# Inverse norms by one power on GpSimd, probabilities turned in pairs of slots, new step orders, and a last feed-forward in two token parts

## The edit

The inverse norm becomes one instruction on GpSimd, a power of -0.5 of the floored sum of squares (128x16), in the even slots; the Ln, the Exp and the four instructions of the refining step are gone, and the factor 0.5 leaves the rotary tables. The probabilities of two slots are turned by four transposes into one whole PSUM bank in the odd slots, and ScalarE copies them out with one instruction of 128x512 in the even slots. The orders of steps inside the slots change on VectorE, TensorE, ScalarE and GpSimd. The feed-forward of the last turn leaves the slots and is done behind them in two token parts, of 384 and 128 tokens, in PSUM banks of its own, with the second product of the turn before and the tails of the first three batches put between; the last batch's output is stored in two parts.

```diff
-    for at_cos, at_sin, s in ((C_COS_Q, C_SIN_Q, 0.5 * QK_SCALE * scale), (C_COS_K, C_SIN_K, 0.5 / scale)):
+    for at_cos, at_sin, s in ((C_COS_Q, C_SIN_Q, QK_SCALE * scale), (C_COS_K, C_SIN_K, 1.0 / scale)):
...
-            return it - lag if 0 <= nominal - lag < TURNS else None
+            return it - lag if 0 <= nominal - lag < TURNS - 1 else None
...
+        LAST = ((0, 3 * P), (3 * P, TOKENS))
+        last_in, last_std = sin_part[:, 0, :], sin_part[:, 1, :]
+        last_mid, last_gate_sb = squares[:, 0, :], rotated[0:HID_MAX, 0:3, :]
...
-            def refine(step, pair, n):
-                done = 3 * pair + step
-                if step == 0:
-                    pool.wait_ge(seed_ready, pair + 1)
-                    pool.tensor_tensor(correction[:, n, :], seed[:, n, :], seed[:, n, :], ALU.mult
-                                       ).then_inc(correction_ready, 1)
-                if step == 1:
-                    pool.wait_ge(correction_ready, done)
-                    pool.tensor_tensor(correction[:, n, :], correction[:, n, :], norm2_floored[:, n, :], ALU.mult
-                                       ).then_inc(correction_ready, 1)
-                if step == 2:
-                    pool.wait_ge(correction_ready, done)
-                    pool.tensor_tensor(correction[:, n, :], threes[:, :], correction[:, n, :], ALU.subtract
-                                       ).then_inc(correction_ready, 1)
-                if step == 3:
-                    pool.wait_ge(correction_ready, done)
-                    pool.tensor_tensor(twice_inv_norm[:, n, :], seed[:, n, :], correction[:, n, :], ALU.mult
-                                       ).then_inc(inv_norm_ready, 1)
...
             def normed_probs(it, nominal, u, s, K):
                 if in_body(nominal, u, s, WEIGH):
                     G, g = K - WEIGH, (s - WEIGH) % SLOTS
                     pool.wait_ge(inv_sum_ready, G + 1)
-                    after(pool, pT_ready, G - 3)
+                    after(pool, pT_ready, (G - 4) // DUO + 1)
...
-            def inverse_norms(it, nominal, u, s, step):
-                if in_body(nominal, u, s, SCALE):
-                    refine(step, 8 * it + 2 * u + (s - SCALE) // 2, (s - SCALE) // 2 % 2)
+            def inverse_norms(it, nominal, u, s):
+                if in_body(nominal, u, s, 2):
+                    pair, n = 8 * it + 2 * u + (s - 2) // 2, (s - 2) // 2 % 2
+                    pool.wait_ge(floored_ready, pair + 1)
+                    pool.tensor_tensor(inv_norm[:, n, :], norm2_floored[:, n, :], minus_half[:, :], ALU.pow
+                                       ).then_inc(inv_norm_ready, 1)
...
                 normed_probs(it, nominal, u, s, K)
                 normed_chunk(it, nominal, u, s, K)
+                inverse_norms(it, nominal, u, s)
             def odd_slot(it, nominal, u, s, K):
                 normed_probs(it, nominal, u, s, K)
-                inverse_norms(it, nominal, u, s, 0)
-                inverse_norms(it, nominal, u, s, 1)
                 if s == 1:
                     next_low(it, nominal, u)
                 if (u, s) == (2, 1):
                     next_weights_low(it, nominal, 0)
+                if (u, s) == (1, 3):
+                    next_tables(it, nominal)
+                normed_chunk(it, nominal, u, s, K)
                 if (u, s) == (2, 3):
                     next_weights_low(it, nominal, 1)
-                inverse_norms(it, nominal, u, s, 2)
-                if (u, s) == (1, 3):
-                    next_tables(it, nominal)
-                inverse_norms(it, nominal, u, s, 3)
-                normed_chunk(it, nominal, u, s, K)
...
                 if in_body(nominal, u, s, KEEP_P):
-                    act.wait_ge(pT_ready, K - KEEP_P + 1)
+                    act.wait_ge(pT_ready, (K - KEEP_P) // DUO + 1)
                     after(act, o_ready, duos(it, u, s, KEEP_P) - 1)
-                    act.copy(probs_T[:, (s - KEEP_P) % 4, :, :],
-                             ps[:, PS_PT, 0:2 * P].rearrange("p (j q) -> p j q", j=2)).then_inc(pT_kept, 1)
+                    act.copy(probs_T[:, s:s + DUO, :, :],
+                             ps[:, PS_PT, :].rearrange("p (a j q) -> p a j q", a=DUO, j=2)).then_inc(pT_kept, 1)
...
-            def log_norms(it, nominal, u, s):
-                if in_body(nominal, u, s, 2):
-                    pair, n = 8 * it + 2 * u + (s - 2) // 2, (s - 2) // 2 % 2
-                    act.wait_ge(floored_ready, pair + 1)
-                    act.activation(log_norm2[:, n, :], norm2_floored[:, n, :], ACT.Ln, scale=LOG_SCALE,
-                                   bias=log_bias[:, :]).then_inc(log_ready, 1)
-            def seed_norms(it, nominal, u, s):
-                if in_body(nominal, u, s, 2):
-                    pair, n = 8 * it + 2 * u + (s - 2) // 2, (s - 2) // 2 % 2
-                    act.wait_ge(log_ready, pair + 1)
-                    act.activation(seed[:, n, :], log_norm2[:, n, :], ACT.Exp, bias=log_shift[:, :], scale=-0.5
-                                   ).then_inc(seed_ready, 1)
...
-                values_out(it, nominal, u, s)
-                log_norms(it, nominal, u, s)
                 if t1 is not None and (u, s) == (3, 2):
                     std_seed(t1)
+                values_out(it, nominal, u, s)
                 square_chunk(it, nominal, u, s, K)
-                seed_norms(it, nominal, u, s)
             def odd_slot(it, nominal, u, s, K, t1, t2):
-                turned_probs(it, nominal, u, s, K)
...
+                largest(it, nominal, u, s, K)
                 if t2 is not None and (u, s) == (0, 0):
                     normed_input(t2)
-                largest(it, nominal, u, s, K)
+                sine_products(it, nominal, u, s, K)
                 norm_sums(it, nominal, u, s, K)
                 if t2 is not None and (u, s) == (1, 0):
                     hidden(t2, 0)
-                sine_products(it, nominal, u, s, K)
-                norm_floor(it, nominal, u, s, K)
+                if t2 is not None and (u, s) == (0, 0):
+                    gate(t2, 0)
                 if t2 is not None and (u, s) == (1, 0):
                     hidden(t2, 1)
                 cosine_product(it, nominal, u, s, K)
-                if t2 is not None and (u, s) == (0, 0):
-                    gate(t2, 0)
                 inverse_sums(it, nominal, u, s, K)
+                norm_floor(it, nominal, u, s, K)
                 rotary_sum(it, nominal, u, s, K)
                 if t1 is not None and (u, s) == (3, 2):
                     inverse_std(t1, 0)
                 if t1 is not None and (u, s) == (3, 0):
                     block_input(t1)
-                if t1 is not None and (u, s) == (3, 2):
-                    inverse_std(t1, 1)
-                if (nominal, u, s) == (TURNS + 1, 0, 2):
-                    for b in range(BATCHES - 1):
-                        tail(b)
-                if t1 is not None and (u, s) == (3, 2):
-                    inverse_std(t1, 2)
-                if t2 is not None and (u, s) == (2, 0):
+                if t2 is not None and (u, s) == (2, 0) and nominal < TURNS:
                     block_output(t2)
             def odd_slot(it, nominal, u, s, K, t1, t2):
                 largest(it, nominal, u, s, K)
                 sine_products(it, nominal, u, s, K)
+                if t1 is not None and (u, s) == (3, 3):
+                    inverse_std(t1, 1)
                 norm_sums(it, nominal, u, s, K)
+                if t1 is not None and (u, s) == (3, 3):
+                    inverse_std(t1, 2)
...
-                    pe.wait_ge(pT_kept, K - VALUES + 2)
+                    pe.wait_ge(pT_kept, (K - VALUES) // DUO + 1)
...
-                    after(pe, pT_kept, G)
-                    for j in range(2):
-                        last = nc.tensor.transpose(ps[:, PS_PT, P * j:P * (j + 1)],
-                                                   probs[:, (s - TURN_P) % SLOTS, 2 * j:2 * j + 2, :]
-                                                   .rearrange("p j k -> p (j k)"), ident)
+                    after(pe, pT_kept, G // DUO)
+                    for side in range(DUO):
+                        for j in range(2):
+                            at = 2 * P * side + P * j
+                            last = nc.tensor.transpose(ps[:, PS_PT, at:at + P],
+                                                       probs[:, (s - TURN_P - 1 + side) % SLOTS, 2 * j:2 * j + 2, :]
+                                                       .rearrange("p j k -> p (j k)"), ident)
                     last.then_inc(pT_ready, 1)
...
+                if t2 is not None and (u, s) == (0, 2):
+                    gate(t2, 2)
                 project_chunk(it, nominal, u, s, K)
                 if t1 is not None and (u, s) == (2, 2):
                     output_product(t1, 0)
+                if t2 is not None and (u, s) == (1, 0):
+                    lin(t2, 1)
```

(178 more changed lines are left out.)

90 lines of the change are left out of this document (66 added, 24 removed).

## The program it belongs to

```python
def l2norm(t):
    return t / jnp.maximum(jnp.linalg.norm(t, axis=-1, keepdims=True), 1e-12)
def attn_layer(x, Wqkv, qs, ksc, Wo):
    ...
    q = l2norm(q) * qs
    k = l2norm(k) * ksc
    q = q * cos * scale + rotate_half(q) * sin * scale
    k = k * cos * inv + rotate_half(k) * sin * inv
    out = local_attention(q, k, v)
    ...
def ffn_layer(x, g, bln, W1, b1, W2, b2):
    mu = x.mean(-1, keepdims=True)
    var = ((x - mu) ** 2).mean(-1, keepdims=True)
    xn = (x - mu) / jnp.sqrt(var + 1e-05) * g + bln
    a, gate = jnp.split(xn @ W1 + b1, 2, -1)
    return a * jax.nn.gelu(gate, approximate=False) @ W2 + b2
for i in range(DEPTH):
    x = attn_layer(shift_tokens(x), Wqkv[i], q_scale[i], k_scale[i], Wo[i]) + x
    x = ffn_layer(shift_tokens(x), ln_g[i], ln_b[i], W1[i], b1[i], W2[i], b2[i]) + x
```

## The kernel as it stood

| what | before |
|---|---|
| median of 3 executions | 1806.85 us (1806.44 to 1810.99) |
| the profiled execution's own time | 1807.32 us |
| its span, first to last instruction | 1805.5 us |
| TensorE matmul busy | 1620.9 us, 90% |
| VectorE busy | 1487.9 us, 82% |
| ScalarE busy | 1432.4 us, 79% |
| GpSimd busy | 946.8 us, 52% |
| chain that ended last | TensorE 50%, ScalarE 24%, VectorE 10%, issue 9% |
| mean granted TensorE clock | 0.981 |

### One profiled run, no edit

The page is one execution under the profiler, slowest core; times in us unless marked ns, Lnnn a source line. Parts: engine busy times, 40 slices in busy tenths (PEclk is TensorE's granted clock), DMA queues, the critical chain, the costliest instruction groups (busy, mean ns, idle before and its releaser), DMA issues.

```text
span 1805.5 us, 79745 instructions
## 1 busy us (share of the span) xinstructions
PE 1620.9 (90%) x30164; PEld 1134.0 (63%) x30164; DVE 1487.9 (82%) x3447; ACT 1432.4 (79%) x5315; POOL 946.8 (52%) x1841
## 2 busy tenths in 40 slices
PE   5689989999899899898998998998999989989986
PEld 5566666666666666566666666666666666666652
DVE  8788888887888888789889888888788888798863
ACT  3498887887878878788789789788798887787871
POOL 2365645645455456366465555564564554555530
PEclk9699999999999999999999999999999999999998
DMA  4022222222222222222222222222222222212210
GB/s 117 25 74 63 60 51 62 58 65 64 54 62 52 56 73 58 61 53 60 63 51 70 73 53 56 62 59 63 63 62 59 53 49 64 62 49 54 51 47 24
DMA packets 205149, 106.30 MB, mean 59 GB/s; under 512 B 33894, under 2 KB 202340, under 8 KB 204772
## 3 DMA queue, kind: packets, MB, share of 16 engines
q1 hardware_dynamic: 202660, 100.14, 22.1%
q10 hardware_dynamic: 2112, 1.05, 0.2%
HBM read 18.38 MB, written 1.05 MB: 11 GB/s over the span
## 4 chain that ended last, share of the span: by engine, by line
PE 50%; ACT 24%; DVE 10%; issue 9%; SPq 4%; DMA 1%; POOL 1%; ACTq 0%; DVEq 0%; POOLq 0%
PE ps L1444 12%; ACT exps L780 11%; PE ps L1456 8%; PE ps L1301 7%; PE ps L1332 5%; PE ps L1379 4%; PE ps L1475 3%; PE ps L1366 3%; PE ps L1498 3%; PE ps L1292 2%; ACT attn_T L819 2%; DVE neg_max L1006 2%; ACT L754 2%; PE ps L1464 2%; ACT k_T L770 1%
## 5 line engine op out<-in xcount | busy, mean ns | idle before, releaser
L780 ACT ACTIVATE exps<-ps,neg_max 128x64 f32<-128x64 f32 x1536 | 466.2, 328 | 117.7 <-DVE neg_max L1006 116.0
L575 POOL TENSOR_TENSOR probs<-exps,inv_sum 128x256 f32<-128x256 f32 x384 | 236.7, 617 | 601.4 <-DVE inv_sum L1012 599.0
L590 POOL TENSOR_TENSOR rotated<-rotated,twice_inv_norm 128x512 f32<-128x512 f32 x384 | 400.4, 1043 | 28.1 <-POOL twice_inv_norm L566 0.4
L780 ACT ACTIVATION_READ_ACCUMULATOR exps<-ps,neg_max 128x1 f32 x1536 | 336.9, 219 | 0.0
L1444 PE MATMUL ps<-wqkv_high,shifted_low 128*128 128x512 f32 x576 | 287.0, 498 | 8.0 <-DVE rotated L1067 6.3
L1029 DVE TENSOR_TENSOR sin_part<-ps,rot 128x256 f32<-128x256 f32 x768 | 286.7, 415 | 7.1 <-ACT squares L828 5.0
L1058 DVE TENSOR_TENSOR ps<-ps,rot 128x512 f32<-128x512 f32 x384 | 266.4, 694 | 2.3 <-issue 0.4
L1067 DVE TENSOR_TENSOR rotated<-ps,sin_part 128x512 f32<-128x512 f32 x384 | 261.3, 680 | 0.5 <-issue 0.3
L1038 DVE TENSOR_REDUCE norm<-squares 128x8 f32<-128x512 f32 x384 | 259.5, 676 | 0.0
L828 ACT ACTIVATE squares<-ps 128x512 f32<-128x512 f32 x384 | 241.4, 629 | 20.9 <-PE ps L1444 20.7
L1332 PE MATMUL ps<-q_buf,v_moved 64*64 64x32 f32 x9216 | 216.8, 221 | 40.3 <-ACT exps L780 30.5
(11 more groups left out here) (156 smaller groups left out, 2924.7 us busy)
## 6 DMA issues: line engine op xcount, KB each, us to landing
v_moved<-v_tokens SPq DMA_DIRECT2D x768, 64.0 KB, 2.1
v_moved<-v_tokens SPq DMA_DIRECT2D x764, 32.0 KB, 1.9
wqkv_raw<-in_L_ffn_Wqkv_dram SPq DMA_DIRECT2D x48, 192.0 KB, 2.6
wo_sb<-in_L_ffn_Wo_dram SPq DMA_DIRECT2D x6, 512.0 KB, 4.7
shifted<-stream SPq DMA_DIRECT2D x24, 128.0 KB, 2.7
shifted<-stream SPq DMA_DIRECT2D x24, 127.8 KB, 2.9
w_sb<-in_L_ffn_W_dram SPq DMA_DIRECT2D x6, 341.0 KB
x_tok<-in_x_dram ACTq DMA_DIRECT2D x4, 256.0 KB, 5.2
```

Of the source, the lines that this page charges most:

```text
L590: pool.tensor_tensor(rotated[:, cs, :].rearrange("p (h d) -> p h d", h=8), rotated[:, cs, :].rearrange("p (h d) -> p h d", h=8), twice_inv ...
L780: last = act.activation(exps[:, s % 2, j, :], ps[:, scores_bank(s), j * KT:(j + 1) * KT], ACT.Exp, bias=neg_max[:, s % 2, j:j + 1], accum_ ...
```

## Forecast, written ahead of the run

The prediction took TensorE to set the pace in the slots, with ScalarE in a loop with it. Gains of 54 us in the slots and 8 us at the end sum to 62 us, for 1745 us, range 1705 to 1790 us.

## Measured

New time over old: 0.9738, so faster.

The kernel after took 1760.54 us (1759.14 to 1764.27) against 1806.64 us before; the ratio is 0.9738, with a 95% interval of 0.9721 to 0.9755. The forecast was 1745 us with a range of 1705 to 1790 us.

What follows compares the result with a forecast made beforehand.

Steps and rivals of the forecast that it cites:

- main step: In the slots: relieving ScalarE removes most of TensorE's waits for it; 0.28 of 0.69 us idle per pair comes back.
- ScalarE is in a loop with TensorE: In the slots: scores, largest, exponents, values, output copy, then scores again in the same bank; TensorE sets the pace.
- The terms of the relief: ScalarE per pair: Ln 334 ns and Exp 327 ns go, two 397 ns copies become one of about 631; 0.82 us less.
- A part turns into waits for VectorE, whose work is left as it was: In the slots: part of the 0.45 us of ScalarE waits per pair becomes waits for VectorE, which is 84% filled.
- TensorE's work stays the same, so only its idle time can come back: In the slots: TensorE's amount of work is unchanged, so the gain is at most its idle 0.69 us per pair.
- The size, 54 us in the slots: In the slots: 0.28 us gained per pair over 192 pairs, 54 us.
- The end, 8 us: Last feed-forward: two token parts let engines overlap and three tails leave the chain; an estimated 8 us.
- A power of up to about 4 us hides: GpSimd in the slots: busy 4.8 of 8.75 us per pair, so a power up to about 4 us costs nothing.
- The rival of a power too slow to hide: GpSimd: a 5 us power needs 9.8 us per pair, ending near 2005 us; slower by over 0.3% overall had 0.09.
- New orders make new waits: Milder rival, in the new orders: new waits eat the gain, about 1800 us; no separate chance given.

## Looking back

### Why the time was in the range though its main step was wrong

The main cause of the 46.1 us is a change of order. The Ln and Exp of the layer norm's deviation went ahead of the copy of the values on ScalarE, and the second and third of three products of the inverse deviation went behind the largest of the next slot on VectorE. With these put back and everything else changed, the kernel took 1810.33 us, as long as before; with these moved alone in the kernel before it took 1784.24 us. Before, they held up the largest once in each turn, and TensorE idled 1.77 us ahead of the scores in the turn shown, and 2.37 us with the relieved ScalarE and the old order; after, that wait is 0.4 us in all of 300 to 1660 us, where it was 44.1 us. The second cause is the power on GpSimd, worth 16.6 us alone and 26 us in the changed kernel. Which of the three moved steps counts most was not tried apart.

- **ScalarE is in a loop with TensorE, and most of TensorE's 0.45 us of waits for it goes as it gets 0.82 us less to do in a pair.** This step failed. The wait was named after ScalarE's copy of the outputs, the last to finish. The chain of waits behind that copy ran through the exponents and the largest back to three products on VectorE and to the Ln and Exp ahead of them, and ScalarE itself idled 1.13 us there. With the power alone, which took 64.9 us off ScalarE, the wait for the copied outputs was 43.1 us where it had been 44.1 us. With the power and the pairs in the old orders, ScalarE had its whole relief (1357.1 us busy against 1432.4 us) and the kernel took 1808.78 us, a ratio of 0.9986 (0.9961 to 1.0011).
- **The terms of the relief.** The Ln and Exp were worth 16.6 us alone and 26 us beside the rest. The copies, counted as a gain of 0.16 us a pair, came with a turn of four transposes ahead of the values; alone this made the kernel slower, 1818.82 us, with the wait for the copied outputs up from 44.1 to 57.7 us and the clock down. The ratios fit a relief that counts where no longer stall is in the way, but what the pairs are worth beside the moved steps was not run.
- **A part turns into waits for VectorE, whose work is left as it was.** The order of VectorE was taken as neutral because its work in all is the same. It was the lever: same instructions, another order.
- **TensorE's work stays the same, so only its idle time can come back.** This left out the clock. It held for the change as a whole, 42.4 us of idle time (184.6 less 142.2) and 4.3 us of busy time, but not for its parts, as the table below shows.
- **The size, 54 us in the slots.** 39.9 us were measured over 22 turns, or 0.227 us in a pair where 0.28 us was forecast. That the sum came near was luck in good part: 0.28 of 0.69 us of idle time was a share of a ceiling, whatever the mechanism, and the step that was given for it did not bring it.
- **The end, 8 us.** The size was right: from the last values to the end 36.0 us became 28.6 us, 7.4 us less. The two token parts and the new place of the tails were not tried apart.
- **A power of up to about 4 us hides.** It took 2.90 us, in place of four refining instructions of 215 to 222 ns each, and raised GpSimd from 946.8 to 1327.1 us of busy time. What waited for GpSimd's output on TensorE was 5.1 us from 300 to 1660 us, in 21 waits of at most 0.3 us. The rival of a power too slow to hide did not come. Its sum, a power of 5 us for 9.8 us of GpSimd in a pair and some 2005 us in all, was wrong: it left the four refining instructions in. Without their 0.88 us a pair would need 8.9 us, and the kernel, by the same working, be some 30 us slower than before and not 200 (an estimate from these rows). How much faster the kernel would be with a power that costs nothing was not tried.
- **New orders make new waits.** There is one, of the projection for VectorE's sum, 11.8 us. Another new wait, of a turn for the copied k, 13.8 us, comes with the pairs and not with the orders: it is 13.0 us with the pairs alone. With the old layer-norm steps the other new orders and the shorter end gave nothing together: 1.0009 with them against 0.9986 without, which the intervals do not tell apart. The end was shorter there too, so in the slots the other new orders did not help: from the first to the 23rd gelu that kernel took 11.7 us more than the kernel before.

The parts do not add. The power alone gave 16.6 us, the moved steps alone 21.9 us, the pairs alone cost about 10.7 us (0.0059 of 1806.64 us), and the end gave 7.4 us: 35 us together, against 46.1 us measured. TensorE's clock has a share in that. The table has the profiled execution of each kernel; a stall is an idle time of over 1 us ahead of the scores, once in a turn, from 300 to 1660 us, and a fall is a clock under 0.90 in one of the four rows of 2 us behind it.

| kernel | TensorE busy, us | TensorE idle, us | mean clock | stalls, us | with a fall |
|---|---|---|---|---|---|
| before | 1620.9 | 184.6 | 0.981 | 1.73 to 1.78 | 1 of 19 |
| power alone | 1624.7 | 168.2 | 0.975 | 1.95 to 1.97 | 9 of 20 |
| pairs alone | 1651.2 | 178.7 | 0.954 | 2.53 to 2.54 | 18 of 19 |
| power and pairs | 1635.4 | 172.3 | 0.966 | 2.36 to 2.50 | 14 of 20 |
| layer-norm steps moved alone | 1618.9 | 162.9 | 0.985 | none | |
| changed, layer-norm steps put back | 1632.0 | 179.4 | 0.972 | 2.36 to 2.50 | 14 of 19 |
| changed, Ln, Exp and refining step put back | 1621.4 | 165.9 | 0.990 | none | |
| changed | 1616.6 | 142.2 | 0.988 | none | |

In every part idle time fell. Where the one stall of a turn grew longer, the clock fell after more of the stalls, and TensorE's busy time rose by 3.8 to 30.3 us; with the pairs alone that was more than the whole loss. The moved steps took the stall away, and with it both costs. That the clock is what makes up the whole difference is not shown. Behind a stall of 2.37 us the row of the granted clock falls to 0.50, the lower of its two levels, 1.2 GHz, and the projection's matmul takes 0.63 instead of 0.39 us. With the layer-norm steps put back, 15.4 of 52.6 us of the longer span were busy time of TensorE and not idle time.

The Trainium skill, "TensorE: Matmul & The Clock Gate", Part 1, says that "the default state is throttled, and activity releases the throttle"; the trace agrees with it here, with the clock at 1.00 ahead of the stall, at 0.50 behind it, and at 1.00 again in the row from 898 us, when TensorE had gone back to work at 892.05 us.

### What to carry to other kernels

When a wait names an engine's last instruction, follow the chain of waits behind it over one full period, and look at the order of the engine where it bends, before counting relief for the engine that is named. A side task that comes once in a turn, like the steps of a layer norm, belongs behind the instruction that the loop waits for, even if the work in all stays the same. Test a compound change by taking the smallest part out of the full one as well as by adding it alone: here the same three steps were worth 49.8 us one way and 21.9 us the other. And split a kernel's span into TensorE's busy and idle time before calling a part useless: the pairs alone cut its idle time by 5.9 us and lost by its busy time.

### What the runs showed of the hardware

A power by GpSimd of 128x16 float32 elements takes 2.90 us, where a product of the same shape took 215 to 222 ns before. TensorE's clock fell after 1 of 19 stalls of 1.73 to 1.78 us, after 9 of 20 of 1.95 to 1.97 us, after 14 of 19 of 2.36 to 2.50 us and after 18 of 19 of 2.53 to 2.54 us, one such stall in each turn; it fell to 0.50 in the case shown, so a longer stall cost more than itself. The length of the stall is not all that counts: in the changed kernel the clock also fell after 3 of 5 stalls of 1.24 to 1.25 us that come ahead of the layer norm's mean. Fewer and larger copies did not help where they came with a new place in the order: the pairs alone took 4.5 us off ScalarE's busy time (1427.9 against 1432.4 us), made the stall of a turn 2.54 us long and the kernel slower.
